# The sorted sequence list of a LoRA kernel cut open as a ring between two sequences of one adapter

## Chip, cores and metric

One core of a Trainium2 chip runs the whole kernel as one program. The metric is device time in microseconds (us), the median of several executions; less is better. The profile is of one execution, and its own time is given with it.

## What is computed

The input `x` is 32 sequences of 64 tokens, each of 1024 features, in fp32. Each sequence has an adapter number (`itok_B_0_15`, 32 random integers from 0 to 15). Cut to what matters here:

```
w = L0_cond_weight[adapter_ids]                  # one 1024x1024 adapter per sequence, 4 MB each
c = einsum('bsi,boi->bso', x, w)                 # stage A: 32 products of 64x1024 by 1024x1024
x = x + (c @ W_base.T + b_base + mixture_of_low_rank_experts(c))
x = x + gelu_ffn_per_head(per_sequence_mix(x)[:, perm])[:, unperm]    # stage B, by 64-feature heads
```

With the reference's seed the 32 numbers are 10 0 11 15 13 4 6 2 9 10 1 10 12 8 6 9 2 2 10 12 5 14 5 11 5 3 1 3 14 0 10 4. Sorted they read 0 0 1 1 2 2 2 3 3 4 4 5 5 5 6 6 | 8 9 9 10 10 10 10 10 11 11 12 12 13 14 14 15: fifteen adapters, and the bar is the middle of the list.

## The kernel before

**Stage A (to about 280 us).** Sequences are sorted by adapter on the chip, so that an adapter is read from memory once. The sorted list is cut in the middle into two lists of 16. Pair `t` is the `t`-th sequence of each list; list `z` (0 or 1) has its own adapter slot in `ring[:, k, z, :]`, 8 blocks `k` of 512 KB each. The two sequences of a pair take 64 columns each of the TensorE array: `adapter_blocks` (L421) issues for each block `k` four matmuls (two halves `h` by two lists `z`), and each fp32 matmul is shown as two records, so a block is 8 records and a pair 64. `block_done` counts finished blocks.

**The order.** VectorE (L818 to L833) makes one key per sequence (adapter number times 32 plus sequence number), ranks the keys, and places each at its rank (`placed`); a matmul with ones (L467) adds them up into one row of 32 sorted keys. From that row come `order[:, 2]` (sequence numbers), `order[:, 1]` (adapter numbers) and `order[:, 3]` (1 where the adapter differs from that of the pair before in the same list; always 1 at the head of each list). `order_ok` then frees SyncE (SP), ScalarE (ACT) and GpSimd (POOL). `order[:, 4]`, finished later (`loads_ok`), holds how many loads each slot must have seen by each pair.

**Loads.** SP's queue issues the adapter blocks in `load_pair(t)`: pair 0 loads both slots, each later pair only the slots that changed, and a block of pair `t` waits for block `k` of pair `t - 1` to be done, whichever slot it goes to. ACT's queue issues the `x_in` loads (L683, one per sequence, 256 KB), two pairs ahead. POOL's queue gathers `base_rows`, eight parts of 512 KB (L323), from the start on; they do not depend on the order.

**TensorE's program at the start** is in this order: the sorting matmul; four transposed parts of the base weight (`turn_base(0)` to `turn_base(3)`, L401, 8 transposes each); then, four times, one block of pair 0 and one `turn_base`; then the last four blocks of pair 0; then pairs 1 to 15. `turn_base(j)` waits for part `j` of `base_rows` and, from `j = 2` on, for ACT to have copied part `j - 2` out of PSUM (`base_turned`, L697). ACT issues its first four `x_in` loads ahead of these copies, and these wait for `order_ok`.

**After a block** VectorE transposes the pair's result into `c_pair` (L862), TensorE multiplies it with the router and low-rank weights (L437) in the middle of the next pair's blocks, and POOL keeps it in `c_all`. Stage B begins when all pairs are done, and runs over 8 groups of 8 steps.

Of the kernel before, what the change touches and what calls it, by code (L numbers as in the profile page):

```python
# [30 lines left out]
I32 = mybir.dt.int32  # L31
ALU = mybir.AluOpType
ACT = mybir.ActivationFunctionType
AX_X = mybir.AxisListType.X

P = 128
SEQS, TOK, D = 32, 64, 1024
# [5 lines left out]
KT = D // P  # L43
# [17 lines left out]
def build(nc, xT, x_seq, ids, adapters, w_base, b_base, lora_a_router, lora_b, mix, up, down, perm, out):  # L61
# [3 lines left out]
    with ctx:  # L65
# [12 lines left out]
        def at(offset, name, shape, dt=F32):  # L78
            return nc.alloc_sbuf_tensor_at(name, shape, dt, offset=offset)
# [28 lines left out]
        my_number = at(c_tok_at + 256, "my_number", [SEQS, 1])  # L108
        number = at(c_tok_at + 384, "number", [SEQS, SEQS])
        my_key = at(c_tok_at + 512, "my_key", [SEQS, 1])  # L110
        all_keys = at(c_tok_at + 640, "all_keys", [SEQS, SEQS])
        smaller = at(c_tok_at + 768, "smaller", [SEQS, SEQS])
        rank = at(c_tok_at + 896, "rank", [SEQS, 1])
        placed = at(c_tok_at + 1024, "placed", [SEQS, SEQS])
        ones = at(c_tok_at + 1152, "ones", [SEQS, P])
        counts = at(c_tok_at + 2048, "counts", [1, 2, 2, PAIRS])
        c_pair = at(c_tok_at + 4096, "c_pair", [P, KT, P])
        act_sb = at(c_tok_at, "act_sb", [P, 4, GT])
# [108 lines left out]
        def _(sp):  # L227
# [8 lines left out]
            def load_pair(t):  # L236
# [15 lines left out]
                if changed is None:  # L252
                    rows_of((0, 1))
                    return
# [62 lines left out]
        def _(pool):  # L317
# [8 lines left out]
            def next_row(rows, stepped, j, n):  # L326
# [4 lines left out]

            pool.iota(number[:, :], pattern=[[1, SEQS]], base=0, channel_multiplier=0,
                      allow_small_or_imprecise_dtypes=True).then_inc(number_ok, 1)
# [64 lines left out]
        def _(pe):  # L398
# [11 lines left out]
            def adapter_blocks(i, half, ks, landed):  # L410
# [3 lines left out]
                for k in ks:  # L414
# [9 lines left out]
                    last.then_inc(block_done, 1)  # L424

            def turn(t):

                pe.wait_ge(c_tok_ok, 2)
                transposes(turn_ps, [c_tok[:, k * P:(k + 1) * P] for k in range(KT)], turn_done)
# [36 lines left out]
            pe.wait_ge(placed_ok, 1)  # L466
            pe.matmul(sorted_ps[:, 0:SEQS], ones[:, :], placed[:, :], start=True, stop=True).then_inc(sorted_done, 1)  # L467
            pe.wait_ge(ident_ok, 2)
# [3 lines left out]
            for k in range(KT // 2):  # L472
                adapter_blocks(0, 0, [k], (16, 16))
                turn_base(KT // 2 + k)
            adapter_blocks(0, 0, range(KT // 2, KT), (16, 16))
            pe.wait_ge(loads_ok, 1)
# [326 lines left out]
        def _(dve):  # L803
# [5 lines left out]
            def sorted_by(ins):  # L809
# [6 lines left out]
            dve.wait_ge(sort_ids_in, 32)  # L816
            dve.wait_ge(number_ok, 3)
            nc.vector.scalar_tensor_tensor(out=my_key[:, :], in0=my_id[:, :], scalar=shift, in1=my_number[:, :],  # L818
                                           op0=ALU.mult, op1=ALU.add)
            sorted_by(nc.vector.scalar_tensor_tensor(out=all_keys[:, :], in0=all_ids[:, :], scalar=shift,  # L820
                                                     in1=number[:, :], op0=ALU.mult, op1=ALU.add))
            sorted_by(nc.vector.tensor_scalar(smaller[:, :], all_keys[:, :], my_key[:, 0:1], None, ALU.is_lt))
            sorted_by(nc.vector.reduce_sum(rank[:, :], smaller[:, :], AX_X))
            nc.vector.tensor_scalar(placed[:, :], number[:, :], rank[:, 0:1], my_key[:, 0:1], ALU.is_equal, ALU.mult) \
                .then_inc(placed_ok, 1)
            dve.wait_ge(sorted_done, 1)
            sorted_by(nc.vector.tensor_copy(order[:, 0, :], sorted_ps[0:1, 0:SEQS]))
            nc.vector.tensor_scalar(order[:, 2, :], order[:, 0, :], SEQS - 1, None, ALU.bitwise_and)
# [3 lines left out]
            nc.vector.memset(order[:, 3, 0:1], 1)  # L832
            nc.vector.memset(order[:, 3, PAIRS:PAIRS + 1], 1).then_inc(order_ok, 1)  # L833
            dve.wait_ge(order_ok, 1)
# [249 lines left out]
```

## Time and profile before

| what | value |
|---|---|
| median of 3 runs | 631.04 us (630.94 to 631.26) |
| the profiled execution | 630.16 us, of which the span is 628.3 us |
| TensorE busy in the span | 605.7 us (96%) |
| VectorE, ScalarE, GpSimd busy | 420.2, 139.4, 134.6 us |
| read from memory, written | 93.89 MB, 8.39 MB |
| adapter loads issued | 120 blocks of 512 KB |

The span runs from the first to the last instruction; the 1.86 us around it are launch and end. Busy TensorE time counts an instruction from its start to its modelled end. Adapter loads are 120 blocks, or 15 adapters of 8 blocks: one for each adapter number that occurs.

### The profile page before, as it was taken

The numbers are of one execution on the slowest core, as the hardware profiler recorded it, in microseconds if no ns is written. First come the engines' busy times: TensorE is split into PE (matmuls) and PEld (weight loads), VectorE is DVE, ScalarE is ACT, GpSimd is POOL, SyncE is SP. The second block draws the span as 40 slices with busy tenths as digits, with TensorE's granted clock in tenths as the row PEclk, the third lists the DMA queues.
The fourth block names the chain that finished last, engine by engine and source line by source line (L and its number), as shares of the span: only waits on it lengthen the run. The fifth ranks groups of instructions, "written<-read, shape, count | busy, mean of one in ns | idle before, by whom it ended". The sixth has DMA issues, their size and how long they took to land.

```text
span 628.3 us, 12954 instructions
## 1 busy us (share of the span) xinstructions
PE 605.7 (96%) x4215; PEld 358.6 (57%) x4216; DVE 420.2 (67%) x1194; ACT 139.4 (22%) x267; POOL 134.6 (21%) x192
## 2 busy tenths in 40 slices
PE   3899999999999999999999999999999999999995
PEld 2434444444444444447676767676766666666662
DVE  2026666666666666698777796767976769776762
ACT  2210000000000000044423442323432326232323
POOL 5000000111111110051032232222322223222222
PEclk9899999999999999999999999999999999999999
DMA  8999881188988888821022222222132222222221
GB/s 281 411 408 387 299 294 61 32 282 303 301 300 307 306 295 294 309 59 59 26 68 80 83 69 89 79 78 79 51 99 75 79 77 77 75 75 75 76 76 59
DMA packets 42273, 102.69 MB, mean 163 GB/s; under 512 B 8322, under 2 KB 17538, under 8 KB 42242
## 3 DMA queue, kind: packets, MB, share of 16 engines
q1 hardware_dynamic: 29762, 71.85, 33.9%
q0 software_dynamic: 6784, 21.51, 9.5%
q10 hardware_dynamic: 5696, 8.95, 4.2%
q8 instruction: 16, 0.26, 0.2%
q14 instruction: 15, 0.12, 0.1%
HBM read 93.89 MB, written 8.39 MB: 163 GB/s over the span
## 4 chain that ended last, share of the span: by engine, by line
PE 90%; SPq 3%; DMA 3%; DVE 2%; issue 1%; ACT 0%; DVEq 0%; POOL 0%; ACTq 0%; POOLq 0%
PE wide L421 33%; PE bank L508 18%; PE bank L575 10%; PE bank L516 9%; PE wide L564 8%; PE y_wide L437 4%; PE y_wide L548 3%; SPq L242 3%; DMA ring<-adapters_dram 2%; PE bank L529 1%; PE bank L528 1%; PE bank L532 1%; DVE c_lo L971 1%; PE bank L445 0%; DMA my_id<-ids_dram 0%
## 5 line engine op out<-in xcount | busy, mean ns | idle before, releaser
L421 PE MATMUL wide<-ring,x_in 128*64 128x512 f32 x1024 | 226.4, 597 | 3.7 <-DMA ring<-adapters_dram 3.7
L421 PEld LDWEIGHTS wide<-ring,x_in 128*64 128x64 f32 x1024 | 86.3, 138 | 128.4 <-issue 128.4
L1008 DVE STREAM_TRANSPOSE x_tok<-xres 32x128 f32<-32x128 f32 x480 | 145.1, 302 | 6.1
L862 DVE STREAM_TRANSPOSE c_pair<-wide 32x256 f32<-32x256 f32 x240 | 107.0, 446 | 62.2 <-issue 35.0
L508 PE MATMUL bank<-c_hi,base_t 128*128 128x512 f32 x512 | 140.1, 397 | 0.0
L508 PEld LDWEIGHTS bank<-c_hi,base_t 128*128 128x128 f32 x512 | 93.5, 188 | 29.1 <-issue 11.0
L736 ACT ACTIVATE act_sb<-wide 128x512 f32<-128x512 f32 x128 | 66.2, 605 | 80.2 <-PE wide L564 80.2
L516 PE MATMUL bank<-c_lo,base_t 128*128 (+1 forms) x256 | 78.1, 390 | 0.1
L374 POOL DMA_INDIRECT out_dram<-xres,row_out x32 | 36.7, 1148 | 183.6 <-DVE xres L1000 183.6
L354 POOL COPY c_all<-c_pair 128x512 f32 x30 | 19.3, 670 | 223.8 <-DVE c_pair L862 223.8
L575 PE MATMUL bank<-act_sb,down_sb 128*64 128x512 f32 x256 | 62.0, 605 | 1.0 <-ACT act_sb L736 1.0
L983 DVE SCALAR_TENSOR_TENSOR xres<-bank,bias,xres 128x512 f32<-128x512 f32 x32 | 24.0, 750 | 57.9 <-PE bank L532 57.8
L516 PEld LDWEIGHTS bank<-c_lo,base_t 128*128 128x128 f32 x256 | 48.0, 188 | 10.6 <-DVE c_lo L971 0.5
L323 POOL DMA_INDIRECT xres<-xT_dram,row_in x32 | 37.8, 1182 | 74.6 <-DMA out_dram<-xres,row_out 68.6
L673 ACT ACTIVATE small<-small 128x1 f32<-128x1 f32 x16 | 3.2, 202 | 227.4 <-DVE small L898 227.4
L749 ACT CAST y_hi<-y_wide 128x512 fp32r<-128x512 f32 x32 | 18.8, 586 | 129.9 <-PE y_wide L548 129.9
L437 PE MATMUL y_wide<-ar_sb,c_pair 128*64 128x136 f32 x512 | 32.9, 279 | 0.8 <-DVE c_pair L871 0.8
L993 DVE TENSOR_TENSOR y_lo<-y_wide,y_hi 128x512 fp32r<-128x512 f32 x32 | 22.1, 690 | 17.0 <-ACT y_hi L749 17.0
L437 PEld LDWEIGHTS y_wide<-ar_sb,c_pair 128*64 128x64 f32 x512 | 30.4, 137 | 1.5 <-DVE c_pair L871 1.0
L575 PEld LDWEIGHTS bank<-act_sb,down_sb 128*64 128x64 f32 x256 | 15.5, 136 | 21.9 <-issue 18.8
L1000 DVE TENSOR_TENSOR xres<-bank,xres 128x512 f32<-128x512 f32 x32 | 22.1, 691 | 5.5 <-PE bank L575 4.7
L548 PEld LDWEIGHTS y_wide<-mix_now,x_tok 64*64 64x64 f32 x1024 | 17.9, 134 | 12.1 <-issue 12.1
(109 smaller groups left out, 424.3 us busy)
## 6 DMA issues: line engine op xcount, KB each, us to landing
ring<-adapters_dram SPq DMA_DIRECT2D x120, 512.0 KB, 5.3
x_in<-x_seq_dram ACTq DMA_DIRECT2D x32, 256.0 KB, 4.4
up_raw<-up_dram SPq DMA_DIRECT2D x64, 64.0 KB, 2.3
down_sb<-down_dram SPq DMA_DIRECT2D x32, 128.0 KB, 2.6
ar_sb<-lora_a_router_dram ACTq DMA_DIRECT2D x1, 544.0 KB, 4.1
mix_sb<-mix_dram SPq DMA_DIRECT2D x32, 16.0 KB
xres<-xT_dram,row_in POOLq DMA_INDIRECT x32, 3.8
out_dram<-xres,row_out POOLq DMA_INDIRECT x32, 3.0
```

What stands on the lines that cost most here:

```text
L323: pool.indirect_dma_start(dst, None, table, bass.IndirectOffsetOnAxis(ap=rows, axis=0)) \
L374: pool.indirect_dma_start(out_rows, bass.IndirectOffsetOnAxis(ap=row_out[:, j:j + 1], axis=0), xres[:, j % XBUF, :], None).then_inc(stored ...
L421: last = pe.matmul(acc[half][h][z * TOK:(z + 1) * TOK, :], x_in[:, half, z, k, :], ring[:, k, z, h * HALF:(h + 1) * HALF], start=(k == 0), ...
L437: last = pe.matmul(router_ps[toks, 0:AR], c_pair[:, k, toks], ar_sb[:, k, :], start=(k == 0), stop=(k == KT - 1), skip_group_check=True)
L508: pe.matmul(c_bank(g, j)[:, :], base_t[:, j, w, k, :], c_hi[:, k, :], start=(k == 0 and w == 0), stop=False)
L516: last = pe.matmul(c_bank(g, j)[:, :], base_t[:, j, 0, k, :], c_lo[:, k, bass.ds(g * GT, GT)], start=False, stop=False)
L548: last = pe.matmul(y_wide[h * HD:(h + 1) * HD, z, p * TOK:(p + 1) * TOK], x1_tok[z * TOK:(z + 1) * TOK, p * P + h * HD:p * P + (h + 1) * H ...
L564: last = pe.matmul(u_ps[2 * m + head][:, :], w[rows, m * P:(m + 1) * P], y[rows, :], start=(n == 0), stop=(n == 2))
L575: last = pe.matmul(d_ps[head * HD:(head + 1) * HD, :], down_sb[:, j % 2, head, m, :], act_sb[:, 2 * m + head, :], start=(m == 0), stop=(m ...
L736: nc.scalar.activation(act_sb[:, i, :], u_ps[i][:, :], ACT.Gelu).then_inc(act_ok, 1)
L862: last = nc.vector.transpose(c_pair[r * SQ:(r + 1) * SQ, :, q * SQ:(q + 1) * SQ], wide[half][q * SQ:(q + 1) * SQ, :, :] .rearrange("p h (k ...
L1008: last = nc.vector.transpose(x1_tok[q * SQ:(q + 1) * SQ, :].rearrange("p (c f) -> p c f", f=P)[:, :, f * SQ:(f + 1) * SQ], xres[f * SQ:(f ...
```

## The change

The sorted keys are seen as a ring. VectorE now places four copies of them in one row `lists` of 128: twice forwards, twice backwards. From the row it works out `cut`, the first place where a sequence has the adapter of the one before it, with preference for the third of three alike. List 0 runs backwards from the place before the cut, list 1 forwards from the cut, 16 each; both are copied out of `lists` at an offset that VectorE loads into registers. Pair 0 thus has one adapter for both sequences.

SP loads only slot 0 for pair 0. At pair 1 it loads slot 1 without waiting (nothing has used it yet) and, if list 0 changes there too, slot 0 after the block before. From pair 2 on the rule is the old one. `twin_blocks` is `adapter_blocks` for pair 0 with both sequences reading slot 0. `order[:, 3]` has 0 at the head of list 1 and 1 behind it.

With the ids above the first three alike are the 2s, and the cut lies between the second and the third. List 0 reads the adapters 2 2 1 1 0 0 15 14 14 13 12 12 11 11 10 10, list 1 reads 2 3 3 4 4 5 5 5 6 6 8 9 9 10 10 10.

```diff
-        number = at(c_tok_at + 384, "number", [SEQS, SEQS])
+        spots = at(c_tok_at + 2304, "spots", [SEQS, 4 * SEQS])
+        number = spots[:, 0:SEQS]
-        placed = at(c_tok_at + 1024, "placed", [SEQS, SEQS])
+        placed = at(c_tok_at + 2816, "placed", [SEQS, 4 * SEQS])
+        lists = at(c_tok_at + 3328, "lists", [1, 4 * SEQS], I32)
...
                 if changed is None:
-                    rows_of((0, 1))
+                    rows_of((0,))
+                    return
+                if isinstance(t, int) and t == 1:
+                    with sp.If(changed[0]):
+                        for k in range(KT):
+                            rows(1, k)
+                            sp.wait_ge(block_done, k + 1)
+                            rows(0, k)
+                    with sp.Else():
+                        for k in range(KT):
+                            rows(1, k)
                     return
...
+            def twin_blocks(ks):
+                for k in ks:
+                    if k == 0:
+                        pe.wait_ge(x_in_in[0], 32)
+                    pe.wait_ge(slot_in[0][k], 16)
+                    for h in range(2):
+                        for z in range(2):
+                            last = pe.matmul(acc[0][h][z * TOK:(z + 1) * TOK, :], x_in[:, 0, z, k, :],
+                                             ring[:, k, 0, h * HALF:(h + 1) * HALF],
+                                             start=(k == 0), stop=(k == KT - 1), skip_group_check=True)
+                    last.then_inc(block_done, 1)
...
-            pe.matmul(sorted_ps[:, 0:SEQS], ones[:, :], placed[:, :], start=True, stop=True).then_inc(sorted_done, 1)
+            pe.matmul(sorted_ps[:, 0:4 * SEQS], ones[:, :], placed[:, :], start=True, stop=True).then_inc(sorted_done, 1)
...
-                adapter_blocks(0, 0, [k], (16, 16))
+                twin_blocks([k])
                 turn_base(KT // 2 + k)
-            adapter_blocks(0, 0, range(KT // 2, KT), (16, 16))
+            twin_blocks(range(KT // 2, KT))
...
-            nc.vector.tensor_scalar(placed[:, :], number[:, :], rank[:, 0:1], my_key[:, 0:1], ALU.is_equal, ALU.mult) \
+            nc.vector.tensor_scalar(placed[:, :], spots[:, :], rank[:, 0:1], my_key[:, 0:1], ALU.is_equal, ALU.mult) \
                 .then_inc(placed_ok, 1)
             dve.wait_ge(sorted_done, 1)
-            sorted_by(nc.vector.tensor_copy(order[:, 0, :], sorted_ps[0:1, 0:SEQS]))
+            sorted_by(nc.vector.tensor_copy(lists[:, :], sorted_ps[0:1, 0:4 * SEQS]))
+            sorted_by(nc.vector.tensor_scalar(order[:, 1, :], lists[:, 0:SEQS], SEQ_BITS, None, ALU.logical_shift_right))
+            nc.vector.memset(equal[:, 0:1], 0.0)
+            sorted_by(nc.vector.tensor_tensor(equal[:, 1:SEQS], order[:, 1, 1:SEQS], order[:, 1, 0:SEQS - 1],
+                                              ALU.is_equal))
+            sorted_by(nc.vector.scalar_tensor_tensor(out=sooner[:, 1:SEQS], in0=equal[:, 0:SEQS - 1],
+                                                     scalar=float(2 * SEQS), in1=sooner[:, 1:SEQS],
+                                                     op0=ALU.mult, op1=ALU.add))
+            sorted_by(nc.vector.tensor_tensor(equal[:, 1:SEQS], equal[:, 1:SEQS], sooner[:, 1:SEQS], ALU.mult))
+            sorted_by(nc.vector.reduce_max(cut[:, 0:1], equal[:, 1:SEQS], AX_X))
+            sorted_by(nc.vector.tensor_scalar(cut[:, 0:1], cut[:, 0:1], 2 * SEQS - 1, None, ALU.bitwise_and))
+            sorted_by(nc.vector.tensor_scalar(cut[:, 1:2], cut[:, 0:1], -1, SEQS, ALU.mult, ALU.add))
+            back, on = (dve.value_load(cut[0:1, z:z + 1], min_val=1, max_val=SEQS - 1) for z in range(2))
+            nc.vector.tensor_copy(order[:, 0, 0:PAIRS], lists[:, bass.ds(back + 2 * SEQS, PAIRS)])
+            sorted_by(nc.vector.tensor_copy(order[:, 0, PAIRS:SEQS], lists[:, bass.ds(on, PAIRS)]))
...
-            nc.vector.memset(order[:, 3, PAIRS:PAIRS + 1], 1).then_inc(order_ok, 1)
+            nc.vector.memset(order[:, 3, PAIRS:PAIRS + 1], 0)
+            nc.vector.memset(order[:, 3, PAIRS + 1:PAIRS + 2], 1).then_inc(order_ok, 1)
```

What is left out is in POOL's program (the number table is made by two instructions of 64 columns in place of one of 32, and one row of falling numbers, `sooner`, is added) and the places of small tiles.

How the order of instructions changes is read off the two programs. On VectorE, before, from the placing of the keys to the release of `order_ok` (its last memset; `bank` is the PSUM row of sorted keys):

```order
L824 TENSOR_SCALAR placed<-number,rank,my_key 32x32 [waits sorting]
L827 CAST order<-bank 1x32 [waits sorted_done]
L828 TENSOR_SCALAR order<-order 1x32 [waits sorting]
L829 TENSOR_SCALAR order<-order 1x32
L830 TENSOR_TENSOR order<-order 1x31 [waits sorting]
L832 MEMSET order 1x1 [waits sorting]
L833 MEMSET order 1x1
```

VectorE of the changed kernel, from the same place to the first of the two register loads (`lists` is the row of four copies, `equal`, `sooner` and `cut` are the small rows that find the cut):

```order
L860 TENSOR_SCALAR placed<-spots,rank,my_key 32x128 [waits sorting]
L863 CAST lists<-bank 1x128 [waits sorted_done]
L864 TENSOR_SCALAR order<-lists 1x32 [waits sorting]
L865 MEMSET equal 1x1 [waits sorting]
L866 TENSOR_TENSOR equal<-order 1x31
L868 SCALAR_TENSOR_TENSOR sooner<-equal,sooner 1x31 [waits sorting]
L871 TENSOR_TENSOR equal<-equal,sooner 1x31 [waits sorting]
L872 TENSOR_REDUCE cut<-equal 1x1 [waits sorting]
L873 TENSOR_SCALAR cut<-cut 1x1 [waits sorting]
L874 TENSOR_SCALAR cut<-cut 1x1 [waits sorting]
L875 TENSOR_LOAD cut [waits sorting]
L875 ISA x2
```

Behind these rows come a second load of the same form, two copies of 16 elements out of `lists` (L876, L877), and then the old rows from L828 on, with one memset more. Three instructions grew from 32 to 128 columns, and eight small ones, two register loads and two copies now stand ahead of `order_ok`, nearly all of them one behind the other through a wait.

On TensorE, before, from the last `turn_base` ahead of pair 0 to the second block of pair 0 (L401 are the transposes, L421 the adapter matmuls; `slot_in1_0` is the landing of block 0 in slot 1):

```order
L401 MATMUL wide<-ident,base_rows 128x128 [waits base_turned,base_in3]
L401 MATMUL wide<-ident,base_rows 128x128 x7
L421 MATMUL wide<-ring,x_in 64x512 [waits slot_in1_0,slot_in0_0,x_in_in0]
L421 MATMUL wide<-ring,x_in 64x512 x3
L401 MATMUL bank<-ident,base_rows 128x128 [waits base_turned,base_in4]
L401 MATMUL bank<-ident,base_rows 128x128 x3
L401 MATMUL y_wide<-ident,base_rows 128x128 x4
L421 MATMUL wide<-ring,x_in 64x512 [waits slot_in1_1,slot_in0_1]
```

The same place of the changed kernel (L422 are the transposes, L457 the matmuls of `twin_blocks`):

```order
L422 MATMUL wide<-ident,base_rows 128x128 [waits base_turned,base_in3]
L422 MATMUL wide<-ident,base_rows 128x128 x7
L457 MATMUL wide<-ring,x_in 64x512 [waits slot_in0_0,x_in_in0]
L457 MATMUL wide<-ring,x_in 64x512 x3
L422 MATMUL bank<-ident,base_rows 128x128 [waits base_turned,base_in4]
L422 MATMUL bank<-ident,base_rows 128x128 x3
L422 MATMUL y_wide<-ident,base_rows 128x128 x4
L457 MATMUL wide<-ring,x_in 64x512 [waits slot_in0_1]
```

No instruction moved or left here; the wait on slot 1 is gone from each block, and the waits on `base_turned` stand where they stood.

## Rows read from the trace of the kernel before

**Rows 1.** The page's head, and what the DMA moved in 40 slices.

```profile
span 628.3 us, 12954 instructions
GB/s 281 411 408 387 299 294 61 32 282 303 301 300 307 306 295 294 309 59 59 26 68 80 83 69 89 79 78 79 51 99 75 79 77 77 75 75 75 76 76 59
```

**Rows 2.** The chain that ended last, in order of time: start, duration (us), what.

```profile
25.80 15.00 DMA ring<-adapters_dram
40.94 10.72 PE wide L421 x48
51.66 1.85 PE y_wide L437 x32
53.51 13.73 PE wide L421 x64
...
69.31 13.73 PE wide L421 x64
```

**Rows 3.** All waits, TensorE on adapter loads: total us, times, longest.

```profile
PE wide L421 <- DMA ring<-adapters_dram: 3.7, 5, 1.4
```

**Rows 4.** Timeline of TensorE, 9 to 44 us: start, duration, instruction, idle before it.

```profile
9.61 1.97 PE L401 MATMUL wide<-ident,base_rows 128*128 128x128 f32 x8 [0.16 <-DMA base_rows<-w_base_dram,perm_sb]
12.66 0.63 PE L401 MATMUL bank<-ident,base_rows 128*128 128x128 f32 x4 [1.08 <-ACT base_rows L697]
13.13 0.60 PE L401 MATMUL y_wide<-ident,base_rows 128*128 128x128 f32 x4
16.06 1.97 PE L401 MATMUL wide<-ident,base_rows 128*128 128x128 f32 x8 [2.33 <-DMA base_rows<-w_base_dram,perm_sb]
18.21 3.68 PE L421 MATMUL wide<-ring,x_in 128*64 128x512 f32 x8 [0.18 <-DMA ring<-adapters_dram]
...
31.05 1.94 PE L421 MATMUL wide<-ring,x_in 128*64 128x512 f32 x8
32.92 1.09 PE L401 MATMUL wide<-ident,base_rows 128*128 128x128 f32 x8
33.94 3.81 PE L421 MATMUL wide<-ring,x_in 128*64 128x512 f32 x16
```

**Rows 5.** Stretches: us, TensorE busy (count), granted clock, DMA share, GB/s.

```profile
15.00:15.50 0.50, 0.00 (x0) 0.53 1.01 406
21.75:22.00 0.25, 0.25 (x4) 0.78 1.05 418
24.00:32.00 8.00, 6.80 (x38) 1.00 1.03 410
```

**Rows 6.** Timeline of VectorE and TensorE, the order, 3 to 5.6 us.

```profile
4.00 0.63 PE L467 MATMUL bank<-placed,ones 32*128 32x32 f32 x2 [4.00 <-DVE placed L824]
4.67 0.18 DVE L827 CAST order<-bank 1x32 int32<-1x32 f32 x1 [0.72 <-PE bank L467]
4.88 0.33 DVE L828 TENSOR_SCALAR order<-order 1x32 int32<-1x32 int32 x1
5.26 0.18 DVE L830 TENSOR_TENSOR order<-order 1x31 int32<-1x31 int32 x1
```

**Rows 7.** Groups of instructions, a VectorE copy of 136 columns from PSUM.

```profile
L889 DVE COPY h_l<-y_wide 128x136 f32<-128x136 f32 x16 | 4.8, 298 | 21.3 <-PE y_wide L437 21.3
```

**Rows 8.** Register loads: VectorE's first two (63 to 66 us), then SP's.

```profile
L917 DVEq TENSOR_LOAD <-order x2: 324/456/589, 63.9 to 65.0; - x2
L917 DVEq SEQ_ASSERT  x2: 23/29/35, 64.8 to 65.6; - x2
...
L234 SPq TENSOR_LOAD <-order x62: 262/266/473, 5.6 to 251.1; - x62
```

**Rows 9.** Timeline of ACT's queue, ACT and SP's queue, 6 to 15.5 us.

```profile
6.51 3.60 ACTq L683 DMA_DIRECT2D x_in<-x_seq_dram  x4
10.15 1.28 ACT L697 ACT_TABLE_LOAD   x1 [10.02 <-issue]
11.44 0.59 ACT L697 COPY base_rows<-bank 128x512 f32<-128x512 f32 x1
...
7.10 8.35 SPq L242 DMA_DIRECT2D ring<-adapters_dram  x11
```

**Rows 10.** DMA issues by tile, and time to landing of `base_rows` and of the second `x_in`.

```profile
ring<-adapters_dram SPq DMA_DIRECT2D x120, 512.0 KB, 5.3
DMA to landing us min/median/max: 4.5/10.3/15.8
DMA to landing us min/median/max: 8.5/8.5/8.5
```

More of the change, by code:

```diff
@@ L113, in build @@
         rank = at(c_tok_at + 896, "rank", [SEQS, 1])
-        placed = at(c_tok_at + 1024, "placed", [SEQS, SEQS])
+        placed = at(c_tok_at + 2816, "placed", [SEQS, 4 * SEQS])
         ones = at(c_tok_at + 1152, "ones", [SEQS, P])
         counts = at(c_tok_at + 2048, "counts", [1, 2, 2, PAIRS])
+        lists = at(c_tok_at + 3328, "lists", [1, 4 * SEQS], I32)
+        sooner = at(c_tok_at + 384, "sooner", [1, SEQS])
+        equal = at(c_tok_at + 1024, "equal", [1, SEQS])
+        cut = at(c_tok_at + 1792, "cut", [1, 2], I32)
         c_pair = at(c_tok_at + 4096, "c_pair", [P, KT, P])
@@ L330, in next_row @@
                 on_its_own()
-            pool.iota(number[:, :], pattern=[[1, SEQS]], base=0, channel_multiplier=0,
+            pool.iota(spots[:, 0:2 * SEQS], pattern=[[0, 2], [1, SEQS]], base=0, channel_multiplier=0,
+                      allow_small_or_imprecise_dtypes=True).then_inc(number_ok, 1)
+            pool.iota(spots[:, 2 * SEQS:4 * SEQS], pattern=[[0, 2], [-1, SEQS]], base=SEQS - 1, channel_multiplier=0,
+                      allow_small_or_imprecise_dtypes=True).then_inc(number_ok, 1)
+            pool.iota(sooner[:, :], pattern=[[-1, SEQS]], base=SEQS, channel_multiplier=0,
                       allow_small_or_imprecise_dtypes=True).then_inc(number_ok, 1)
@@ L816, in _ @@
             dve.wait_ge(sort_ids_in, 32)
-            dve.wait_ge(number_ok, 3)
+            dve.wait_ge(number_ok, 5)
             nc.vector.scalar_tensor_tensor(out=my_key[:, :], in0=my_id[:, :], scalar=shift, in1=my_number[:, :],
@@ L820, in _ @@
             sorted_by(nc.vector.scalar_tensor_tensor(out=all_keys[:, :], in0=all_ids[:, :], scalar=shift,
-                                                     in1=number[:, :], op0=ALU.mult, op1=ALU.add))
+                                                     in1=number, op0=ALU.mult, op1=ALU.add))
             sorted_by(nc.vector.tensor_scalar(smaller[:, :], all_keys[:, :], my_key[:, 0:1], None, ALU.is_lt))
             sorted_by(nc.vector.reduce_sum(rank[:, :], smaller[:, :], AX_X))
-            nc.vector.tensor_scalar(placed[:, :], number[:, :], rank[:, 0:1], my_key[:, 0:1], ALU.is_equal, ALU.mult) \
+            nc.vector.tensor_scalar(placed[:, :], spots[:, :], rank[:, 0:1], my_key[:, 0:1], ALU.is_equal, ALU.mult) \
```

## The prediction

> **What bounds the kernel now.** I read the page's head first and then the chain that ended last in order of time, because the change touches only the start and the loads. The chain [rows 2] names a DMA once: an adapter load issued at 25.80 that landed 15.0 us later, at 40.94. From there on it is TensorE: a pair of 64 matmul records takes 13.73 us, and one pair with its router work takes 15.8 us (53.51 to 69.31). So the kernel is a stretch ahead of pair 1 that is held by something, and then TensorE without a gap. Whatever the change moves in the first 43 us is moved one for one in the end time, if nothing later opens a new gap.
>
> Next I asked what TensorE waited for. On adapter loads it waited five times, 3.7 us in all [rows 3], all of it in pair 0. That is little against the 15 us in the chain. The timeline [rows 4] shows why: between loads TensorE has its own work in pair 0. A block and a `turn_base` together take 33.94 - 31.05 = 2.89 us, and eight transposes alone 1.09 us. Also, the same eight transposes take 1.97 us at 9.61 and at 16.06, and the first block takes 3.68 us against 1.94 later. That is the granted clock [rows 5]: half (1.2 GHz) from 15.0 on, after TensorE had done its last transposes at 13.73 and stood idle, and full (2.4 GHz) again at about 21.9, after 5.8 us of work from 16.06 on. Here is the point for the change: taking away loads can give back the 3.7 us of waits and little else, unless the work itself starts earlier.
>
> In these terms pair 1 starts at 40.94 plus one block (13.73 / 8 = 1.72), at 42.66. That is the number to beat.
>
> **Part 1: eight loads fewer ahead of pair 1.** Slot 1 is no longer needed for pair 0. Eight blocks of 512 KB [rows 10] at 410 GB/s [rows 5] are 4.19 MB / 0.410 = 10.2 us. The last block of pair 0 would land at 40.94 - 10.2 = 30.7, and if the DMA engines stood idle for the whole delay of part 2 (they do not, POOL's gathers are in flight), at 34.8. Pair 1's slot 1 follows at once, a block each 1.28 us, faster than TensorE uses one (1.72). The waits of 3.7 us go.
>
> **Part 2: the order is ready later.** Ahead of `order_ok` there is more on VectorE, one thing behind the other.
> - Three instructions of 128 columns in place of 32. A copy of 136 columns from PSUM takes 0.298 us [rows 7], that of 32 takes 0.18 [rows 6]: 0.12 each, 0.36 together. Bounds: 0.2, and 1.0 if the matmul's 0.63 grew most.
> - Eight small instructions. Start to start these chains take 0.21 us (4.67 to 4.88), and 0.38 for the pair from 4.88 to 5.26 [rows 6]. I take 0.24 for seven and 0.06 for the memset: 1.74. Bounds 1.5 and 2.7 (0.38 each).
> - Two register loads. VectorE's first two took from 63.9 to 65.6 with what belongs to them [rows 8]: 1.7 us. Bounds: 0.6 (two of SP's at 0.27, nothing else) and 2.2 (two first ones of 0.59, with the rest). I take 1.7, since it is the same engine and the first use.
> - Two copies of 16 and a memset: 0.3, bounds 0.2 and 0.5.
>
> Together 4.1 us, between 2.5 and 6.4. `order_ok` moves from 5.6 to 9.7.
>
> The Trainium skill ("DMA: Bandwidth & Descriptors", section "Latency and other measured facts") gives a `tensor_load` a floor of about 600 ns. The rows have 589 ns for a first one only, 324 ns for the second and 262 ns at least. By the page the two loads would be 1.2 us where the rows have 0.91, the order 0.29 later and the end 0.15 later. This trace is below the floor, so the rows decide.
>
> **Part 3: who is behind `order_ok`.** SP's ring loads go from 7.10 to 11.2; they have time, by part 1. ACT does not: its first four `x_in` issues run from 6.51 to 10.11, then a table load of 1.28, and only then the copies of the transposed base [rows 9]. On the second half of the first copy TensorE waited until 12.66 [rows 4]. All of that is behind the order and moves by 4.1: TensorE resumes at 16.8, with `turn_base(2)` and `turn_base(3)` still to do, where before it had only `turn_base(3)` left at 16.06. The parts of `base_rows` are there by then: they start landing after 4.5 us [rows 10] and have less beside them.
>
> From 16.8 TensorE's work is 2 x 1.09 + 4 x 2.89 + 4 x 1.72 = 20.6 us at the full clock, so pair 1 would start at 37.4. The clock: TensorE now idles from about 11 to 16.8, so the clock will have fallen, as it did at 15.0. I take the same return at 21.9. The 5.1 us from 16.8 to there do half their work, a loss of 2.6: pair 1 at 40.0. The same sum for before gives 16.06 + 1.09 + 11.56 + 6.88 + 2.9 + 3.7 = 42.2, which is 0.4 short of 42.66. So the gain is 2.3 to 2.7, and I take 2.5.
>
> Are the loads in time for that? Block 7 is wanted at 40.0 - 1.72 = 38.3 and lands between 30.7 and 34.8. The second `x_in` is closest: issued about 7.6 + 4.1 = 11.7, and 8.5 us to landing [rows 10], makes 20.2; the first block is due at 16.8 + 2 x 1.97 = 20.7. If it came 1 us later, up to 0.5 us of the gain is gone.
>
> **Part 4: later pairs.** The adapter 10 is now in both lists, so 16 adapters are read instead of 15, and at pair 10 both slots change at once, where before one slot changed at most after pair 0. A pair with one change asks for 4.19 + 0.52 MB in 15.8 us, 298 GB/s, which is what the slices of 294 to 309 show [rows 1]. Pair 10 asks for 8.91 MB, 21.7 us at 410 GB/s. Its blocks may start behind block 0 of pair 9, and block 7 is due 15.8 + 7 x 1.72 + 2.07 (the router work) = 29.9 us after pair 9 began. It lands at about 1.7 + 1 (SP's register loads) + 21.7 + 1.5 = 26. So 4 us are left, and the earlier blocks have more. I cost this at nothing; the cover is TensorE's 15.8 us per pair. POOL's two extra tables end ahead of its first gather and ahead of the keys, which both wait for DMAs: nothing.
>
> **Sum.** 0 (part 4) - 2.5 us. The profiled execution of 630.16 would be 627.7; the median lies 0.88 above it, so 631.04 becomes 628.5. With the order at its bounds pair 1 starts at 39.2 or 41.1, because at the low clock a microsecond of delay costs half of one: gains of 3.5 and 1.6, or 627.5 to 629.4.
>
> **Rivals.**
> - *The whole transfer is gained.* For it: the chain names the DMA. Then pair 1 starts 10.2 us earlier, 620.8. Against it: TensorE's own 20.6 us of work behind ACT's copies do not end before 37.4 at any clock.
> - *The clock does not fall, or is back at once.* Pair 1 at 37.4, a gain of 5.3: 625.7. For it: where TensorE resumed at 12.66 after a wait of 1.08 the clock was full. Against it: the gap is now near 5 us and the trace has the fall after 1.3.
> - *The clock comes back later.* If it needs the 3.7 us of adapter matmuls that preceded the return (18.21 to 21.9), it returns at 20.7 + 3.7 = 24.4, the loss is 3.8, pair 1 at 41.2, a gain of 1.5: 629.6. Together with a late order it is no change. Against it: between 9.61 and 12.66 transposes alone preceded the rise (1.97 for eight, then 0.63 for four).
> - *Pair 10 stalls, slower.* The two loads at once land late. Each microsecond beyond the 4 spare ones is a microsecond of TensorE. To end over 0.2% slower, it must eat 4 + 2.5 + 1.3 = 7.8 us, which is a rate of 8.91 / 29.5 = 302 GB/s in place of 410; at 290 GB/s the time is 632.8. For it: rows of 294 to 309 exist. Against it: those were all that was asked.
> - *The change doesn't do what it says.* Without three alike or two alike among the ids pair 0 would gain nothing; the ids have them.
>
> **How the numbers follow.** The bound on ACT and TensorE, with pair 1 between 39.2 and 41.1: 0.58. The clock back later, 0.12, of which half lies within 0.2% (1.26 us, about what a measurement of this kernel can tell from no change). The clock kept: 0.14. The whole transfer: 0.04. Pair 10's stall: 0.07, and smaller stalls that only eat the gain: 0.05. The range from 625.6 to 630.4 holds the first three, 0.84. Faster 0.58 + 0.06 + 0.14 + 0.04 = 0.82; same 0.06 + 0.05 = 0.11; slower 0.07.
>
> **What would show it.** The memset that ends the order at 9.7 (8.1 to 12.0); ACT's table load at about 14.2; `turn_base(2)` at 16.8 right behind ACT's first copy; no wait on adapter loads in pair 0; the clock at half until about 21.9; pair 1's router work 9 us behind the start of pair 1, at 49.1 where it was 51.66; 128 adapter issues; and at pair 10 no wait. I am wrong if TensorE waits for DMA in pair 0 again, if ACT's copies do not follow the order, or if a gap stands at pair 10.

## The result and the profile after

The changed kernel takes 629.48 us (median of 20 runs, 626.91 to 630.82) beside 631.02 us for the kernel before (20 runs, 630.19 to 631.87): a ratio of 0.9972, with a 95% interval of 0.9962 to 0.9982. It is faster by about 1.5 us, where 2.5 were forecast. Its runs lie 3.9 us apart, those of the kernel before 1.7.

The profiled execution took 628.44 us, with a span of 626.4. The page's head and slices, and the adapter loads, to compare with [rows 1, 10]:

```profile
span 626.4 us, 13001 instructions
GB/s 265 409 319 286 293 303 289 311 294 308 304 383 405 387 296 297 30 48 46 27 79 70 90 76 77 79 79 80 55 96 75 80 77 77 75 75 75 76 76 60
ring<-adapters_dram SPq DMA_DIRECT2D x128, 512.0 KB, 5.8
```

The burst at the start is shorter (one slice of 409 where [rows 1] has 411, 408 and 387), and a new one of three slices (383, 405, 387) stands between 172 and 219 us. The 128 loads are 16 adapters. The chain that ended last, in order of time, against [rows 2]:

```profile
11.30 10.14 DMA x_in<-x_seq_dram
21.48 1.94 PE wide L457 x8
...
33.12 7.02 PE wide L457 x32
40.14 8.58 PE wide L442 x40
...
182.86 13.76 DMA ring<-adapters_dram
196.75 10.52 PE wide L442 x48
```

Ahead of pair 1 the chain no longer has an adapter load; it has the second load of pair 0's tokens. And it has an adapter load in the middle of stage A, at pair 10. TensorE at the start, against [rows 4]:

```profile
9.53 1.97 PE L422 MATMUL wide<-ident,base_rows 128*128 128x128 f32 x8
16.33 1.09 PE L422 MATMUL bank<-ident,base_rows 128*128 128x128 f32 x4 [4.83 <-ACT base_rows L733]
17.21 1.06 PE L422 MATMUL y_wide<-ident,base_rows 128*128 128x128 f32 x4
18.06 1.91 PE L422 MATMUL wide<-ident,base_rows 128*128 128x128 f32 x8
21.48 1.94 PE L457 MATMUL wide<-ring,x_in 128*64 128x512 f32 x8 [1.51 <-DMA x_in<-x_seq_dram]
...
39.97 8.75 PE L442 MATMUL wide<-ring,x_in 128*64 128x512 f32 x40
```

TensorE waits 4.83 us for ACT's first copy, runs sixteen transposes at half speed, waits 1.51 us for the tokens, and then has pair 0 without a gap. Pair 1 starts at 39.97, 2.7 us ahead of the 42.66 that the prediction works out for before. VectorE and TensorE while the order is made, against [rows 6]:

```profile
4.05 0.79 PE L503 MATMUL bank<-placed,ones 32*128 32x128 f32 x2 [4.05 <-DVE placed L860]
4.88 0.28 DVE L863 CAST lists<-bank 1x128 int32<-1x128 f32 x1 [0.89 <-PE bank L503]
...
6.42 0.14 DVE L874 TENSOR_SCALAR cut<-cut 1x1 int32<-1x1 int32 x1
8.25 0.16 DVE L876 COPY order<-lists 1x16 int32 x1 [1.68 <-issue]
...
9.19 0.06 DVE L884 MEMSET order<- 1x1 int32 x1
```

The last memset ends at 9.25 where it ended at 5.56. The 1.68 us in front of L876 are the two register loads. ACT behind it, against [rows 9]:

```profile
10.20 3.59 ACTq L719 DMA_DIRECT2D x_in<-x_seq_dram  x4
13.82 1.28 ACT L733 ACT_TABLE_LOAD   x1 [13.69 <-issue]
15.11 0.59 ACT L733 COPY base_rows<-bank 128x512 f32<-128x512 f32 x1
```

Everything on ACT is 3.7 us later than before, the whole length of the order's delay. Pair 10 has the new gap. Its blocks in the timeline of TensorE (the router work of pair 9 ends at 192.65, and the records behind it are blocks 5 and 6, then block 7 with pair 11):

```profile
192.65 3.60 PE L442 MATMUL wide<-ring,x_in 128*64 128x512 f32 x16
196.75 10.52 PE L442 MATMUL wide<-ring,x_in 128*64 128x512 f32 x48 [0.50 <-DMA ring<-adapters_dram]
...
209.14 6.21 PE L442 MATMUL wide<-ring,x_in 128*64 128x512 f32 x28
```

From 192.65 to 209.14 are 16.49 us where a pair takes 15.80: 0.69 us lost. One more wait is new. At the start of stage B TensorE multiplies with `c_lo`, the low-order part of stage A's result, which VectorE makes. First the kernel before, then the changed one:

```profile
293.35 4.15 PE L516 MATMUL bank<-c_lo,base_t 128*128 128x512 f32 x16
...
291.11 2.91 PE L552 MATMUL bank<-c_lo,base_t 128*128 128x512 f32 x12
294.45 1.18 PE L552 MATMUL bank<-c_lo,base_t 128*128 128x512 f32 x4 [0.43 <-DVE c_lo L1022]
```

This wait stands in all twelve traces with the new order (0.35 to 0.50 us), and neither in the kernel before nor in it with a late order. Why VectorE is later there is not shown. TensorE's lead over the kernel before falls by 0.35 us at this place, from 2.22 (the router work behind pair 10 ends at 211.36 and 209.14) to 1.87 (the first transposes of stage B start at 299.03 and 297.16).

With it the gain of this execution adds up. At a mark that both traces have, the end of the router work in pair 1 (53.31 before, 50.40 after), the start gains 2.9 us. That is 0.2 more than 2.7, because the last block of pair 0 stood behind a wait before, and such a block takes 1.94 us and not 1.72. So 2.91 - 0.69 - 0.35 = 1.87, which is the difference of the spans, 628.3 and 626.4. Outside the span the changed kernel takes 2.04 us against 1.86. What is left is 1.7 us, from 630.16 to 628.44.

### The profile page after: what moved, and what is told of

It is laid out like the page before. It is cut to its first block, busy times and chain, and to the rows that moved or that the text cites. A ratio compares the mean times of both kernels' runs of the same rounds, so it can differ in the third digit from the quotient of the medians.

```text
span 626.4 us, 13001 instructions
## 1 busy us (share of the span) xinstructions
PE 604.0 (96%) x4215; PEld 349.7 (56%) x4216; DVE 421.8 (67%) x1205; ACT 139.7 (22%) x267; POOL 135.0 (22%) x194
## 4 chain that ended last, share of the span: by engine, by line
PE 91%; DMA 4%; DVE 2%; issue 1%; DVEq 0%; ACTq 0%; ACT 0%; POOL 0%; SPq 0%; POOLq 0%
PE wide L442 31%; PE bank L544 18%; PE bank L611 10%; PE bank L552 9%; PE wide L600 8%; PE y_wide L473 4%; PE y_wide L584 3%; PE wide L457 2%; DMA ring<-adapters_dram 2%; DMA x_in<-x_seq_dram 2%; PE bank L565 1%; PE bank L568 1%; PE bank L564 1%; DVE c_lo L1022 1%; PE wide L422 0%
## 5 line engine op out<-in xcount | busy, mean ns | idle before, releaser
L442 PE MATMUL wide<-ring,x_in 128*64 128x512 f32 x960 | 209.1, 592 | 0.5 <-DMA ring<-adapters_dram 0.5
L442 PEld LDWEIGHTS wide<-ring,x_in 128*64 128x64 f32 x960 | 72.6, 137 | 125.3 <-issue 125.3
L611 PEld LDWEIGHTS bank<-act_sb,down_sb 128*64 128x64 f32 x256 | 15.4, 136 | 21.9 <-issue 18.8
```

The lines of the kernel that those rows point to most:

```text
L442: last = pe.matmul(acc[half][h][z * TOK:(z + 1) * TOK, :], x_in[:, half, z, k, :], ring[:, k, z, h * HALF:(h + 1) * HALF], start=(k == 0), ...
L611: last = pe.matmul(d_ps[head * HD:(head + 1) * HD, :], down_sb[:, j % 2, head, m, :], act_sb[:, 2 * m + head, :], start=(m == 0), stop=(m ...
```

## The experiments

Each kernel was run beside the kernel before; ratios are to that, with their 95% intervals.

**The changed kernel again** (no edit), since its own runs lie so far apart.

> The changed kernel once more, beside the other three. Its 20 runs lay between 626.91 and 630.82, far wider than the kernel before (630.19 to 631.87), and the profiled one had a wait of 0.5 us at block 7 of pair 10. My theory: two things spread it, the stall at pair 10 (0.7 us in the one trace) and the clock at the start; so pair 1 starts between 39.5 and 41.5 in any profile, and pair 10 loses 0.5 to 3 us. Rival: the spread is all in the start, and pair 10 loses 0.7 in every run. Expected ratio to before 0.997, spread over 3 us.

Measured: 629.56 us (626.57 to 630.30, 12 runs), ratio 0.9968 (0.9954 to 0.9982). The kernel before, in 33 runs beside it, lay between 630.13 and 633.90, all but three of them below 632.1. TensorE at the start of its trace:

```profile
18.06 1.91 PE L422 MATMUL wide<-ident,base_rows 128*128 128x128 f32 x8
21.24 3.68 PE L457 MATMUL wide<-ring,x_in 128*64 128x512 f32 x8 [1.26 <-DMA x_in<-x_seq_dram]
24.85 0.65 PE L422 MATMUL bank<-ident,base_rows 128*128 128x128 f32 x4
...
41.46 8.75 PE L442 MATMUL wide<-ring,x_in 128*64 128x512 f32 x40
```

The granted clock in the same trace (stretch, us, TensorE busy, clock, DMA share, GB/s):

```profile
22.00:23.00 1.00, 1.00 (x5) 0.50 1.04 404
24.50:25.00 0.50, 0.50 (x3) 0.68 1.06 418
25.00:26.00 1.00, 1.00 (x10) 1.00 1.02 406
```

Same program, same landing of the tokens (21.24 and 21.48), but the first block takes 3.68 in place of 1.94, and pair 1 starts at 41.46 in place of 39.97. The clock came back at 24.8 here and, by the block's duration, ahead of 21.5 there. That accounts for the 1.5 us between the two starts. Pair 10 lost 0.8 us. A **third run** of the same kernel, later and on another chip:

> The changed kernel a third time, beside the version with the first cut and two parts later. From the runs so far: 626.5 to 630.8, median 629.5; in the trace the first block of pair 0 takes 1.94 or 3.68 us, pair 1 starts between 39.9 and 41.6, and pair 10 loses 0.6 to 1.1 us. Rival: pair 10 loses nothing on this chip, as in one trace with the same cut.

Measured: 628.06 us (627.30 to 630.39, 6 runs), ratio 0.9952 (0.9937 to 0.9968). In its trace the first block took 3.68 from 20.69 on, pair 1 started at 41.40, and pair 10 lost 0.55 us. The median is 1.4 us below the 629.5 expected. Of three traces, two have the late clock.

The record has the mean granted clock of every run, with a trace or without. Of the 38 runs of the changed kernel in the three sets, 19 have 0.990 to 0.992, as the two traces with the late clock do (0.990 and 0.991); their median is 629.7 us. The other 19 have 0.994 to 1.000, as the first trace does (0.999); their median is 628.0. The two medians are 1.6 us apart, the two starts of pair 1 in the traces 1.5. That these two groups are the two starts is argued from three traces and not shown, and it is not the whole spread: five runs of the second group took 629.1 to 630.7.

**Another cut**, without a pair behind pair 1 at which both slots change:

```diff
-                                                     scalar=float(2 * SEQS), in1=sooner[:, 1:SEQS],
+                                                     scalar=0.0, in1=sooner[:, 1:SEQS],
```

> The cut is taken at the first two alike (between the two 0s) by giving three alike no preference. Pair 0 still reads one adapter, 15 adapters are read in place of 16, and both slots change at once only at pair 1, where slot 1 needs no wait. My theory: the stall at pair 10 was the price, so with it gone pair 1 starts at about 40.0 as before, no later wait on adapter loads is left, and the time is 0.7 to 2 us below the changed kernel, about 628.0, with a spread under 2 us. Rival: the spread and the rest of the time come from the start alone; then the gain is at most 0.7 us and the spread stays over 3 us. Second rival: 8 MB at pair 1 stall pair 1 instead, and the time is that of the kernel before or more.

Measured: 629.20 us (627.94 to 630.01, 9 runs), ratio 0.9973 (0.9962 to 0.9984). The trace has no wait of TensorE on an adapter load at all; the same place as above:

```profile
178.07 13.90 PE L442 MATMUL wide<-ring,x_in 128*64 128x512 f32 x64
193.88 13.90 PE L442 MATMUL wide<-ring,x_in 128*64 128x512 f32 x64
209.68 5.75 PE L442 MATMUL wide<-ring,x_in 128*64 128x512 f32 x26
```

15.8 us from pair to pair: the loss at pair 10 is gone, and the spread is 2.1 us in place of 3.7. The median moved by 0.4 only, within the intervals, where 0.7 to 2 us were expected. Pair 1 started at 41.20, with the late clock. So the stall is real in the traces, and there it is smaller than the late clock (0.55 to 0.8 us against 1.4 to 1.5); that its removal makes the kernel faster is not shown by these medians.

**Both slots at pair 0**, with the new order and lists:

```diff
-                    rows_of((0,))
+                    rows_of((0, 1))
                     return
-                if isinstance(t, int) and t == 1:
...
-                twin_blocks([k])
+                adapter_blocks(0, 0, [k], (16, 16))
```

> The new order and the new lists, but pair 0 loads both slots again (the same adapter twice) and its second sequence reads slot 1, as before the change. My theory: pair 0 is held by its loads again, 16 blocks of it, and the DMA engines lost little while the order was computed, since the gathers kept them at 290 to 340 GB/s; pair 1 starts at 42.7 to 43.7, and with the loss at pair 10 the time is 0.5 to 3 us above the kernel before (ratio 1.001 to 1.005). Rival, the order's 3.6 us are serial with the loads: pair 1 at 46.3, 4 us or more above (1.007 or more).

Measured: 632.37 us (631.95 to 633.13, 11 runs), ratio 1.0019 (1.0006 to 1.0031). The last block of pair 0 and the start of pair 1:

```profile
41.28 10.72 PE L432 MATMUL wide<-ring,x_in 128*64 128x512 f32 x48 [0.63 <-DMA ring<-adapters_dram]
```

Pair 1 starts at 41.28 + 1.72 = 43.0, within the 42.7 to 43.7 of the theory, and pair 10 loses 1.6 us. Against the changed kernel beside it (629.56) the single adapter of pair 0 is worth 2.8 us. In the two traces 1.75 of it lies at the start (the router work of pair 1 ends at 53.65 against 51.90, and here the first block had the full clock) and 1.1 at pairs 9 and 10, where this kernel waits longer; why it does is open.

**The old kernel with a late order**:

```diff
+            for _ in range(17):
+                sorted_by(nc.vector.tensor_copy(smaller[0:1, :], smaller[0:1, :]))
             nc.vector.memset(order[:, 3, 0:1], 1)
```

> The kernel before, with 17 small dependent copies on VectorE ahead of the release of the order, 3.6 us in all; loads and lists are as before. My theory: the loads of both slots bound pair 0, and their end moves by what the DMA engines could not move meanwhile, some 60 to 100 GB/s over 3.6 us, 0.3 to 0.4 MB: 0.5 to 1 us slower, ratio 1.001 to 1.002. Rival, the order is serial with everything behind it: 3.6 us slower, 1.006.

Measured: 631.40 us (630.47 to 631.90, 11 runs), ratio 1.0002 (0.9991 to 1.0014). The last block of pair 0 in its trace:

```profile
41.36 10.72 PE L421 MATMUL wide<-ring,x_in 128*64 128x512 f32 x48 [0.28 <-DMA ring<-adapters_dram]
```

The 0.5 to 1 us that were expected do not show in the time. In the trace the start of pair 1 moves by 0.4 us for a delay of about 4. With two slots to load the order is hidden under the loads; with one it is not, as the wait on ACT above shows.

**TensorE kept busy** in the gap, by 20 matmuls of the identity whose result is not used:

```diff
             for j in range(KT // 2):
+                if j == 2:
+                    for i in range(20):
+                        pe.matmul(acc[0][0][:, 0:P], ident[:, :], ident[:, :], start=True, stop=True)
                 turn_base(j)
```

> The changed kernel with 20 matmuls of the identity, 128 columns each, between the second and the third group of transposes, in the gap where TensorE waits for ACT (11.5 to 16.3); their result is not used. My theory: the spread and the missing gain come from the clock, which is still at half when the first block of pair 0 runs in some runs (3.68 us in one trace, 1.94 in the other); with TensorE busy it is at full from the first block on in every run, pair 1 starts at 39.5 to 40.0, the runs lie within 1.5 us of each other and the median is 628.0 to 628.5, 1 to 1.5 below the changed kernel. Rival: the landing of the second load of the tokens is what spreads it; then the spread stays at 3 us and the median moves less than 0.5.

Measured: 628.82 us (627.25 to 630.11, 6 runs), ratio 0.9966 (0.9953 to 0.9979). The spread is 2.9 us, so the forecast of 1.5 fell. The trace says why:

```profile
11.12 5.31 PE L508 MATMUL wide<-ident 128*128 128x128 f32 x40
...
17.28 1.06 PE L422 MATMUL wide<-ident,base_rows 128*128 128x128 f32 x8
21.70 2.66 PE L457 MATMUL wide<-ring,x_in 128*64 128x512 f32 x8 [3.35 <-DMA x_in<-x_seq_dram]
24.28 1.12 PE L422 MATMUL bank<-ident,base_rows 128*128 128x128 f32 x4
...
41.77 8.75 PE L442 MATMUL wide<-ring,x_in 128*64 128x512 f32 x40
```

The transposes ran at full speed (eight in 1.06 where they took 1.91) and were done at 18.3, but the tokens landed at 21.7 as ever. The wait moved behind the transposes, 3.35 us of it, and the clock fell behind that wait instead: its row reads 1.00 up to 22, 0.89 from 22 to 23 and 0.50 from 23 to 24, and the transposes at 24.28 are at half speed again. What TensorE gained ahead of the tokens was given back. In this trace pair 10 lost nothing.

**Three parts of the base weight later**:

```diff
             for j in range(KT):
+                if j == 5:
+                    pool.wait_ge(x_in_in[0], 32)
                 gather(base_rows[:, j, :, :].rearrange("p k o -> p (k o)"), w_base, perm_sb[:, j:j + 1], base_in[j])
```

> The changed kernel with parts 5 to 7 of the base weight gathered only after the tokens of pair 0 have landed. My theory: pair 0 starts when its tokens land (waits of 1.5 and 1.3 us in two traces), and they land late because three queues share the DMA engines; with one of them resting they land 2 us or more sooner, at 19.5 or earlier, so the first block follows the transposes at 20.0 without a wait, and pair 1 starts 1.2 to 1.5 us sooner at the same clock. If the clock comes back no sooner for it, half of that is lost: the time is 0.7 to 1.5 us below the changed kernel. Rival: the gathers come too late and the transposes inside pair 0 wait for them, 0 or slower.

Measured: 628.68 us (627.95 to 630.18, 8 runs), ratio 0.9969 (0.9958 to 0.9980). The time from issue to landing of the second load of the tokens, which was 10.1 us in the changed kernel:

```profile
DMA to landing us min/median/max: 6.3/6.3/6.3
```

TensorE in the same trace:

```profile
18.14 1.91 PE L424 MATMUL wide<-ident,base_rows 128*128 128x128 f32 x8
19.98 2.72 PE L459 MATMUL wide<-ring,x_in 128*64 128x512 f32 x8
...
26.29 1.09 PE L424 MATMUL wide<-ident,base_rows 128*128 128x128 f32 x8 [0.70 <-DMA base_rows<-w_base_dram,perm_sb]
...
40.01 8.75 PE L444 MATMUL wide<-ring,x_in 128*64 128x512 f32 x40
```

The first block follows the transposes without a wait, as expected, 1.3 to 1.5 us sooner than in the first two traces. It takes 2.72 us, as the clock comes back within it, at about 21.5. Part 5 is 0.7 late, and pair 1 starts at 40.01. Against the two traces with the late clock it is 1.4 us sooner, against the first trace no sooner. The 0.7 to 1.5 us expected in the time are not shown: no changed kernel ran beside it, and its ratio of 0.9969 lies among the changed kernel's own three (0.9972, 0.9968, 0.9952). In this trace pair 10 lost 1.06 us.

**All of it at once**: in addition ACT issues only pair 0's tokens ahead of the first four copies, its table is loaded at the start, and 4 and 8 matmuls of the identity bridge the waits.

```diff
+            act.wait_ge(ident_ok, 2)
+            nc.scalar.copy(x1_tok[:, 0:1], ident[:, 0:1])
             act.wait_ge(order_ok, 1)
             load_x(0, 0)
-            load_x(1, 1)
             for j in range(KT):
+                if j == KT // 2:
+                    load_x(1, 1)
                 act.wait_ge(base_tr, j + 1)
```

> The changed kernel with four edits at the start: parts 5 to 7 of the base weight gathered after the tokens of pair 0; ACT copies the first four transposed parts after issuing the tokens of pair 0 alone, with its table loaded at the start; 4 and 8 matmuls of the identity to keep TensorE busy. The cut is the change's own, so both slots change at pair 10. My theory: the first block starts at 16.5 to 18, at the full clock, and pair 1 18.5 us later, at 35 to 36.5; pair 10 costs 0.7 as before; the time is 625.0 to 626.5. Rival, the loads of pair 0 now arrive too late for blocks 1 to 3 and TensorE waits for them: pair 1 at 37.5 or later, 627 or more.

Measured: 630.52 us (628.30 to 631.90, 11 runs), ratio 0.9989 (0.9975 to 1.0003). The time is the rival's, but what came late was another load, as the first blocks of pair 0 show:

```profile
17.94 1.94 PE L459 MATMUL wide<-ring,x_in 128*64 128x512 f32 x8 [1.16 <-DMA x_in<-x_seq_dram]
...
26.30 1.97 PE L424 MATMUL wide<-ident,base_rows 128*128 128x128 f32 x8 [3.53 <-DMA base_rows<-w_base_dram,perm_sb]
28.20 3.68 PE L459 MATMUL wide<-ring,x_in 128*64 128x512 f32 x8
```

The first block starts at 17.94 at the full clock and no block waits for its adapter, but part 5 of the base weight is now 3.5 us late, the clock falls in that wait, and pair 1 starts at 42.9. With the **first cut** the same four edits gave:

> The same four edits, with the cut at the first two alike. My theory: nothing is lost at pair 10; all of 12.6 MB of adapters, 4.2 of base weight and 1.6 of the rest must land before the last block of pair 1, at 410 GB/s about at 49 to 50, and it is due at about 50: a wait of 0 to 1 us there. The time is 624.5 to 626. Rival: the load at pair 1 costs more than pair 10 did, 626.5 or more.

Measured: 629.29 us (628.12 to 630.87, 11 runs), ratio 0.9976 (0.9964 to 0.9989), with part 5 late by 3.4 us as well and no wait at pair 1. So the 624.5 to 626 expected were missed for the cause that the run before this had, and not for the rival's, a load at pair 1. The same with **only parts 6 and 7 later** and 12 matmuls in place of 8:

> The four edits with the cut at the first two alike once more, but only parts 6 and 7 of the base weight wait for the tokens of pair 0 (part 5 came 3.4 us late when it waited too), and 12 in place of 8 matmuls of the identity bridge the wait for the tokens. My theory: the tokens land 1 us later than in the trace before this (17.9), the first block starts at 18.5 to 19.5 at the full clock, no part of the base weight is late, and pair 1 starts at 37 to 38; no later wait: 625.5 to 627.0, and the runs lie within 1.5 us. Rival: part 6 is late as part 5 was, and the clock falls again in that wait; then pair 1 starts at 39.5 or later, 628 or more.

Measured: 628.24 us (628.06 to 628.83, 5 runs), ratio 0.9965 (0.9951 to 0.9978). The first block started at 18.96 at the full clock, part 6 came 1.4 late, pair 1 started at 38.95 and then waited 0.2 and 0.6 us for adapters. The 625.5 to 627.0 expected were missed. The time is the rival's (628 or more), but its fall of the clock is not the cause, since four transposes behind the wait for part 6 took 0.66 us; the trace shows these three waits, 2.3 us in all. The spread is down to 0.8 us.

**First cut, and parts 6 and 7 later**, nothing else:

> The changed kernel with two edits: the cut at the first two alike, and parts 6 and 7 of the base weight gathered after the tokens of pair 0. My theory: the loss at pair 10 is gone (0.7 to 1.0 us) and the tokens land 1 us sooner, so the first block follows the transposes after at most 0.5 us; pair 1 starts at 39.5 to 41 as the clock comes back; 627.0 to 628.8. Rival: the two do not add up, since the clock comes back no sooner for an earlier block; then it is at 629.0 or above, as with the cut alone.

Measured: 628.10 us (627.42 to 628.14, 5 runs), within the 627.0 to 628.8 expected, ratio 0.9956 (0.9942 to 0.9969). Pair 1 started at 39.32, and one wait of 0.6 us on an adapter stands in it. Then once more, beside the third run of the changed kernel:

> The version with the first cut and parts 6 and 7 later, once more, on the chip of the changed kernel. My theory: 0.8 to 1.4 us below the changed kernel, with runs within 1.5 us. Rival: no difference beyond the spread of the changed kernel.

Measured: 628.22 us (627.72 to 628.54, 5 runs), ratio 0.9951 (0.9939 to 0.9964), where the changed kernel beside it had 628.06 in six runs. The spread is 0.8 us against 3.1; the medians do not differ there. That this version is faster than the changed kernel is therefore not shown; its gain on the kernel before, 2.4 and 3.1 us in two sets of runs, is.

## Why the prediction was right, and where it was not

The measured 629.48 lies within the stated range, 1.0 above the 628.5 of the sum. Of the prediction's own signs of being wrong, two came: TensorE waited for a DMA in pair 0 (the tokens), and a gap stands at pair 10. The direction and the path through ACT were right; that the size came out near owes something to errors that cancel.

- **What bounds the start.** Right: of the 10.2 us of loads taken away, 1.2 to 2.7 came back at the start of pair 1 in the three traces. With the loads put back (both slots) pair 1 is at 43.0, and with the order alone made late it is at 43.1.
- **Part 2, the order.** 4.1 us forecast, 3.7 measured. The small instructions took 0.2 us from start to start and the register loads 1.68. The page of the Trainium skill that has 600 ns for such a load ("DMA: Bandwidth & Descriptors", "Latency and other measured facts") was again above the rows: VectorE's two took 0.554 and 0.314 us.
- **Part 3, ACT behind the order.** Right: the table load at 13.82 (14.2 forecast), the transposes at 16.33 (16.8), right behind ACT's first copy.
- **The tokens.** Mis-sized: the second load was to land at 20.2, 8.5 us after its issue; it took 10.1 and landed at 21.4, and the first block waited 0.7 to 1.5 us in three traces. In the first trace this wait is made good, as TensorE resumed 0.5 us sooner than forecast and the clock was full when the block began; so it is luck that the 40.0 forecast for pair 1 and the 39.97 measured agree. With three gathers held back the landing took 6.3. The Trainium skill ("DMA: Bandwidth & Descriptors", "Queues, rings and completion order") says that each DMA engine takes turns between the queues that have work, a packet at a time. The runs agree in so far as taking work from POOL's queue alone brought ACT's load 3.8 us forward; another way of sharing between the queues could show the same.
- **The clock's return.** Taken at 21.9, as before; it was ahead of 21.5 in one trace and at about 25 in two. The rival of the late return, priced at pair 1 at 41.2, is what two of three traces show (41.46, 41.40), and the median of 629.48 is near its 629.6; its chance of 0.12 was far too low. Its working, a return 3.7 us after the first block begins, is not borne out: it was 3.6 and 4.6 us in these two traces, and 1.6 with the gathers held back. What decides the moment stays open.
- **Part 4, pair 10.** This step failed: "So 4 us are left, and the earlier blocks have more. I cost this at nothing". Of six traces with this cut and one adapter at pair 0, five lost 0.55 to 1.06 us there and one nothing. Block 7 landed 30.4 us after pair 9 began (196.6 against 166.2), not 26, and was due at 29.9. SP issued pair 10's first block 4.3 us after pair 9 began, not 2.7: its four register loads, put at 1 us, took from 167.5 to 170.0. And the DMA engines moved little more than 300 GB/s until 177, not 410 (stretch, us, busy time of TensorE, its weight loads, VectorE, ACT and POOL, clock, DMA share, GB/s):

```profile
171.00:174.00 3.00, 3.00 (x18) 1.00 (x16) 2.76 (x7) 0.00 (x0) 0.00 (x0) 1.00 0.98 304
177.00:180.00 3.00, 3.00 (x18) 1.00 (x14) 2.53 (x14) 0.20 (x1) 0.64 (x1) 1.00 1.02 410
```

The rest is bytes: by such stretches 9.9 MB moved from the first issue to the landing, where 8.91 were counted; pair 9's last block, issued at 166.53, was still in flight. In the forecast's terms these are 1.6 us of later start, 1.7 of lower rate and 2.5 for the further 1.0 MB, less the 1.5 added for the landing, which the bytes contain: 4.3 of the 4.4 us. The rival on this stall has a slip as well. At 290 GB/s the 8.91 MB take 30.7 us, 5.0 beyond the 4 spare ones, which makes 633.5 and not 632.8.

What is missing from 2.5 in the first execution, 0.8 us, is 0.7 at pair 10, 0.35 at `c_lo`, which the prediction did not have, and 0.2 outside the span, less the 0.4 that the start gained beyond the forecast. In the two traces with the late clock the start has 1.4 to 1.5 us less. How many untraced runs have it is argued above from their granted clocks only, and why the runs lie 3.9 us apart in one set and 3.1 in another is not settled by traces of single executions; that stays open.

## What to carry to other kernels

A wait in a chain is worth what the next thing in line leaves of it. So price the work behind a load before the load itself, and ask what the new producer of addresses (here the order) holds up on every queue. A schedule whose mean load fits can still stall where two loads fall together: count from when the queue can issue, not from when the buffer is free. Where a wait is removed ahead of TensorE, look where the next one stands; a gap that moves can cost the clock a second time.

## What the runs showed of the hardware

The granted clock of the first profile of the changed kernel reads 1.00 from the start, also where eight transposes took 1.91 us (at 18.06), which is their time at a granted 0.50 in the second trace (stretch, us, TensorE busy, clock, DMA share, GB/s):

```profile
19.00:20.00 1.00, 0.98 (x5) 1.00 1.02 414
```

The trace of the kernel before has the same at 9.61 [rows 4]: eight transposes in 1.97 us, where its row reads 1.00; the prediction took them for half speed, which [rows 5] does not show. In these traces the durations of equal instructions (1.06 or 1.91, 1.94 or 3.68) tell the early clock better than its row.
